# One-hots of 128 slots and four columns in place of 64 slots and eight, without the placing products, in the token search of a mixture-of-experts kernel

### Which function is being tuned?

```python
x = x + 0.5 * ffn(layernorm(x), ...)
x = x + attention(layernorm(x), ...)     # 16 heads, chunks of 128 tokens
x = x + 0.5 * ffn(layernorm(x), ...)

def ffn(h, gate_w, Wg, Wu, Wd, Sg, Su, Sd):          # h: 4096 tokens x 256
    scores = softmax(h @ gate_w.T).T                  # 16 experts x 4096 tokens
    topk_weight, topk_idx = top_k(scores, 512)        # each expert takes 512 tokens
    xg = h[topk_idx]
    g, u = einsum('ecd,eid->eci', xg, Wg), einsum('ecd,eid->eci', xg, Wu)    # i: 1024
    eo = einsum('eci,edi->ecd', gelu(g) * u, Wd) * topk_weight[..., None]
    out = zeros_like(h).at[topk_idx].add(eo)
    return out + gelu(h @ Sg.T) * (h @ Su.T) @ Sd.T
```

### Which lines change?

A slot is now one of 128 partitions and a column one of four, where a slot was one of 64 and a column one of eight. The one-hot of a token has 128 elements in place of 64 and its code four columns in place of eight. The product of both then has the 512 tokens already as 128 partitions by four columns, so the copy to `found`, the two placing products with `ident` and `upper`, and the copy to `placed` go; the indices are made from the product itself after one copy of half of it. In the preparing stage four of the compare steps go, since there are three column bounds in place of seven.

```diff
-HALF = P // 2
-COLS = CAP // HALF
+COLS = CAP // P
...
         sl = slice(k * self.PIECE, (k + 1) * self.PIECE)
-        wide = [P, self.PIECE, HALF]
+        wide = [P, self.PIECE, P]
         dve.tensor_tensor(self.r.ONEHOT[:, sl, :], self.con["slots"].unsqueeze(1).broadcast_to(wide),
...
         for t in range(NT):
-            ins = pe.matmul(bank[0:HALF, 0:2 * COLS], self.r.ONEHOT[:, t, :],
+            ins = pe.matmul(bank[:, 0:2 * COLS], self.r.ONEHOT[:, t, :],
                             self.r.CODE[:, t, :, :].rearrange("p k v -> p (k v)"), start=t == 0, stop=t == NT - 1)
         ins.then_inc(self.found, 1)
 
-    def copy(self, dve, n, bank):
+    def index(self, dve, n, bank, q):
         dve.wait_ge(self.found, n + 1)
-        at_least(dve, self.placed, n)
-
-        dve.tensor_copy(self.r.FOUND[:].rearrange("p h c v -> p c h v"),
-                        bank[0:HALF, 0:2 * COLS].rearrange("p (c h v) -> p c h v", h=2, v=2)).then_inc(self.copied, 1)
-
-    def place(self, pe, n, bank):
-
-        pe.wait_ge(self.copied, n + 1)
-        half = [self.r.FOUND[:, h].rearrange("p c v -> p (c v)") for h in range(2)]
-        pe.matmul(bank[:, HALF:HALF + COLS], self.con["ident"][0:HALF, :], half[0], start=True, stop=False)
-        pe.matmul(bank[:, HALF:HALF + COLS], self.con["upper"], half[1], start=False, stop=True).then_inc(self.placed, 1)
-
-    def index(self, dve, n, bank, q):
-        dve.wait_ge(self.placed, n + 1)
-        dve.tensor_copy(self.r.PLACED[:].rearrange("p c v -> p (c v)"), bank[:, HALF:HALF + COLS]).then_inc(self.read, 1)
-        dve.wait_ge(self.read, n + 1)
-        dve.scalar_tensor_tensor(self.r.IDX[q][:], self.r.PLACED[:, :, 1], float(P), self.r.PLACED[:, :, 0], ALU.mult,
+        found = bank[:, 0:2 * COLS].rearrange("p (c v) -> p c v", v=2)
+        dve.tensor_copy(self.r.ROW[:], found[:, :, 0]).then_inc(self.hit, 1)
+        dve.wait_ge(self.hit, 2 * (n + 1))
+        dve.scalar_tensor_tensor(self.r.IDX[q][:], found[:, :, 1], float(P), self.r.ROW[:], ALU.mult,
                                  ALU.add).then_inc(self.idx_ready, 1)
...
-            if k in (4, 5):
-                for c in range(2, 5) if k == 4 else range(5, COLS):
-                    rc.step(dve.scalar_tensor_tensor(COL[:], RANK, float(c * HALF + 1), COL[:], ALU.is_ge, ALU.add))
+            if k == 4:
+                for c in range(2, COLS):
+                    rc.step(dve.scalar_tensor_tensor(COL[:], RANK, float(c * P + 1), COL[:], ALU.is_ge, ALU.add))
...
-                    if u == 3 and not final:
-                        fd.copy(dve, e, TP[0])
...
-            pe.wait_ge(fd.read, x)
+            pe.wait_ge(fd.idx_ready, x)
...
-                    if u == 3 and not final:
-                        fd.place(pe, e, TP[0])
...
-        self.ONEHOT = m.sb("onehot", [P, NT, HALF], BF16)
-        self.FOUND = m.sb("found", [HALF, 2, COLS // 2, 2])
-        self.PLACED = m.sb("placed", [P, COLS // 2, 2])
+        self.ONEHOT = m.sb("onehot", [P, NT, P], BF16)
+        self.ROW = m.sb("found_row", [P, COLS])
```

More of the change, by code:

```diff
@@ L279, in __init__ @@
         self.con, self.r = con, r
-        self.made, self.hit, self.found, self.copied, self.placed, self.read, self.idx_ready = (
-            m.sem(n) for n in ("onehot_made", "code_hit", "found", "found_copied", "placed", "placed_read", "idx_ready"))
+        self.made, self.hit, self.found, self.idx_ready = (
+            m.sem(n) for n in ("onehot_made", "code_hit", "found", "idx_ready"))
     def code(self, dve, x, n):
@@ L289, in code @@
                           ALU.is_equal).then_inc(self.hit, 1)
-        dve.wait_ge(self.hit, n + 1)
+        dve.wait_ge(self.hit, 2 * n + 1)
         dve.tensor_tensor(self.r.CODE[:, :, :, 0], self.r.HIT[:], self.con["row"].unsqueeze(2).broadcast_to(wide),
@@ L679, in tensor @@
                 fd.find(pe, 0, RP[0])
-            if k == AT_FIND + 1:
-                fd.place(pe, 0, RP[0])
             if k == AT_TURN:
                 r.wait_gathered(pe, 0, 1)
-                pe.wait_ge(fd.read, 1)
+                pe.wait_ge(fd.idx_ready, 1)
                 for c in range(DC):
@@ L754, in step @@
                                         RP[0][:].rearrange("p (t b e) -> p e b t", b=NB, e=E)))
-                rc.step(dve.tensor_scalar(COL[:], RANK, float(HALF + 1), None, ALU.is_ge))
-            if k in (4, 5):
-                for c in range(2, 5) if k == 4 else range(5, COLS):
-                    rc.step(dve.scalar_tensor_tensor(COL[:], RANK, float(c * HALF + 1), COL[:], ALU.is_ge, ALU.add))
+                rc.step(dve.tensor_scalar(COL[:], RANK, float(P + 1), None, ALU.is_ge))
+            if k == 4:
+                for c in range(2, COLS):
+                    rc.step(dve.scalar_tensor_tensor(COL[:], RANK, float(c * P + 1), COL[:], ALU.is_ge, ALU.add))
             if k == 5:
                 rc.step(dve.tensor_copy(r.COL[:].rearrange("p e t -> p (e t)"), COL[:]))
-                rc.step(dve.scalar_tensor_tensor(RANK, COL[:], -float(HALF), RANK, ALU.mult, ALU.add))
+                rc.step(dve.scalar_tensor_tensor(RANK, COL[:], -float(P), RANK, ALU.mult, ALU.add))
                 rc.step(dve.tensor_scalar(r.SLOT[:].rearrange("p e t -> p (e t)"), RANK, 1.0, None, ALU.subtract))
@@ L770, in step @@
             if k == AT_FIND:
-                fd.copy(dve, 0, RP[0])
-            if k == AT_FIND + 1:
                 fd.index(dve, 0, RP[0], 0)
@@ L1989, in _ @@
             output(NC - 1)
-CONSTANTS = [("ident", (P, P), F32), ("same", (P, P), F32), ("prior", (P, P), F32), ("slots", (P, HALF), BF16),
-             ("cols", (P, COLS), BF16), ("upper", (HALF, P), F32), ("row", (P, 1), F32), ("tile", (P, NT), F32),
+CONSTANTS = [("ident", (P, P), F32), ("same", (P, P), F32), ("prior", (P, P), F32), ("slots", (P, P), BF16),
+             ("cols", (P, COLS), BF16), ("row", (P, 1), F32), ("tile", (P, NT), F32),
              ("unit", (P, 1), F32), ("bits", (P, ROUNDS + 1), U32),
@@ L2043 @@
         "prior": ((p[:, None] % E == p % E) & (p[:, None] < p)).astype(f),
-        "slots": np.tile(np.arange(HALF), (P, 1)).astype(ml_dtypes.bfloat16),
+        "slots": np.tile(np.arange(P), (P, 1)).astype(ml_dtypes.bfloat16),
         "cols": np.tile(np.arange(COLS), (P, 1)).astype(ml_dtypes.bfloat16),
-        "upper": np.eye(HALF, P, HALF, dtype=f),
         "row": p.astype(f)[:, None],
```

### What did one profiled run look like?

The page is one execution under the profiler, slowest core; times in us unless marked ns, Lnnn a source line. Parts: engine busy times, 40 slices in busy tenths (PEclk is TensorE's granted clock), DMA queues, the critical chain, the costliest instruction groups (busy, mean ns, idle before and its releaser), DMA issues. The chain is left out here.

```text
span 2064.5 us, 35964 instructions
## 1 busy us (share of the span) xinstructions
PE 1916.9 (93%) x12476; PEld 1696.7 (82%) x12476; DVE 1425.1 (69%) x3036; ACT 776.1 (38%) x1356; POOL 443.7 (21%) x353
## 2 busy tenths in 40 slices
PE   5999999999999994799999994999999999999996
PEld 4888888888888883698999983787888888888885
DVE  6775767777677763777777655676676777767763
ACT  6323333333333331344444434533333333333331
POOL 0001232323323232011111110000133232322322
PEclk9999999999999997899999996999999999999998
DMA  7423454444435432734554405522444454443531
GB/s 230 112 35 65 111 126 109 116 122 107 123 105 123 116 84 70 183 107 128 142 139 115 114 28 174 158 28 55 111 109 124 105 124 114 113 125 101 124 103 21
DMA packets 154366, 227.09 MB, mean 110 GB/s; under 512 B 23892, under 2 KB 102292, under 8 KB 154004
## 3 DMA queue, kind: packets, MB, share of 16 engines
q1 hardware_dynamic: 120804, 182.51, 30.9%
q0 software_dynamic: 33024, 43.01, 12.3%
q10 hardware_dynamic: 432, 0.20, 0.1%
HBM read 170.09 MB, written 63.44 MB: 113 GB/s over the span
## 5 line engine op out<-in xcount | busy, mean ns | idle before, releaser
L117 PE MATMUL f_bank<-f_xth,f_w_part 128*128 128x512 f32 x2560 | 871.1, 399 | 0.0
L117 PEld LDWEIGHTS f_bank<-f_xth,f_w_part 128*128 128x128 f32 x2560 | 482.2, 188 | 97.6
L117 PEld LDWEIGHTS f_bank<-f_w_part,f_h_part 128*128 128x128 f32 x3840 | 503.8, 189 | 45.8 <-ACT f_xn_or_y L1096 10.4
L117 PE MATMUL f_bank<-f_w_part,f_h_part 128*128 128x256 f32 x3840 | 517.3, 285 | 12.1 <-DVE f_h_part L385 7.7
L117 PE MATMUL f_bank<-f_xtl,f_w_part 128*128 128x512 f32 x1280 | 503.3, 393 | 0.0
L362 ACT ACTIVATE f_x_or_hidden<-f_bank 128x512 f32<-128x512 f32 x320 | 192.1, 600 | 679.8 <-PE f_bank L117 679.7
L369 DVE TENSOR_TENSOR f_x_or_hidden<-f_x_or_hidden,f_bank 128x512 f32<-128x512 f32 x320 | 219.3, 685 | 296.3 <-ACT f_x_or_hidden L362 165.0
L117 PEld LDWEIGHTS f_bank<-f_xtl,f_w_part 128*128 128x128 f32 x1280 | 241.3, 189 | 37.4
L931 DVE TENSOR_TENSOR f_w_part<-f_w_raw,f_w_part 128x768 fp32r<-128x768 f32 x248 | 236.2, 953 | 36.6 <-ACT f_w_part L889 36.5
L385 DVE TENSOR_TENSOR f_h_part<-f_x_or_hidden,f_h_part 128x512 fp32r<-128x512 f32 x320 | 221.4, 692 | 29.8 <-ACT f_h_part L378 13.3
L889 ACT ACTIVATE f_w_part<-f_w_raw 128x768 fp32r<-128x768 f32 x248 | 209.2, 844 | 0.0
(11 more groups left out here) (205 smaller groups left out, 1928.3 us busy)
## 6 DMA issues: line engine op xcount, KB each, us to landing
f_w_raw<-in_expert_w SPq DMA_DIRECT2D x248, 384.0 KB, 3.1
at_k_stack<-k_rows SPq DMA_DIRECT2D x189, 64.0 KB, 2.5
at_q_stack<-q_rows SPq DMA_DIRECT2D x21, 512.0 KB, 7.5
table<-f_xn_or_y SPq DMA_DIRECT2D x16, 512.0 KB, 4.6
q_rows<-at_q_part SPq DMA_DIRECT2D x32, 256.0 KB, 2.7
k_rows<-at_k_part SPq DMA_DIRECT2D x32, 256.0 KB, 9.4
f_x_or_hidden<-in_x SPq DMA_DIRECT2D x8, 512.0 KB, 5.7
x_after_ffn<-f_xn_or_y POOLq DMA_DIRECT2D x8, 512.0 KB, 6.3
```

What stands on the lines that cost most here:

```text
L117: ins = pe.matmul(out, lhs[a], rhs[b], start=first and n == 0, stop=last and n == 2, skip_group_check=True)
```

### What were the times without the change?

| | |
|---|---|
| time, median of 3 (lowest to highest) | 2070.64 us (2067.86 to 2072.8) |
| the profiled execution, its own time | 2066.33 us |
| its span in the profile | 2064.5 us |
| PE busy (matmul) | 1916.9 us (93%) |
| PEld busy (weight load) | 1696.7 us (82%) |
| DVE busy | 1425.1 us (69%) |
| ACT busy | 776.1 us (38%) |
| POOL busy | 443.7 us (21%) |
| mean granted clock of TensorE | 0.973 of full speed |

### Did it help?

Run time went down by 0.58%.

| | before | changed |
|---|---|---|
| time, median of 6 (lowest to highest) | 2069.58 us (2067.0 to 2072.8) | 2057.25 us (2056.39 to 2060.27) |
| ratio, 95% interval | | 0.9942 (0.993 to 0.9955) |
| the profiled execution | 2066.33 us | 2057.16 us |
| its span in the profile | 2064.5 us | 2055.4 us |
| DVE busy | 1425.1 us | 1471.1 us |

The kernel became 12 us (0.6%) faster, where 33 us slower was forecast. The clock is the same.

A forecast was written before the change was run, and what follows sets the result against it. TensorE was taken to bound the expert loop; 1.0 (wait) + 0.7 (finding products) - 0.6 (placing products) = 1.1 us for each of 30 searches, 33 us, and nothing in the preparing stages: 2103 us, range 2074 to 2111 us.

The forecast's parts named there:

- The finding products: The 32 finding products of a search in the expert loops: 57 ns apart in place of 34, 0.7 us more.
- The sum of columns: Spacing of products on TensorE: loaded and multiplied columns taken one after the other, 34 ns for 64 and 16.
- The rival: Loading 128 columns takes half of the 34 ns for a pair: about -0.1 us each search, 2067 us; chance 0.2.
- The wait in unit 1: Down products of unit 1 in the expert loops: doubled one-hot pieces make TensorE wait about 1.0 us.
- The length of the pieces: One-hot pieces on VectorE: each piece of 512 elements, 0.69 us, grows by about 0.53 us when doubled.
- unit 0: Expert loop's unit 0: one-hot growth, less what the code saves, falls into VectorE's 1.23 us wait for ScalarE.
- The placing products: The placing products in the expert loops go, which saves about 0.6 us a search with the switch.
- The preparing stages: The stages outside the expert loops: nothing that counts was expected to change there.

### Why the kernel became faster, and why the prediction was wrong

**The main cause.** The kernel became 12 us faster because, for each search of an expert's tokens, two gains on TensorE outweigh one loss, and because the preparing stages have the gains without the loss. A unit's length is taken from the start of its down products to the next unit's. In the expert loops the two placing products are gone (4.94 to 4.21 us, 0.73 us less); the 32 finding products with a load of 128 columns are shorter than those with 64 (5.51 to 5.10 us in the kernel before with this load alone changed, 0.41 us less); and TensorE waits for VectorE, whose one-hot pieces in unit 1 are twice as long (0.85 us in that unit, and 0.10 in the next, 0.95 us more). The 0.10 is taken as the wait's, since that unit is 5.20 us long in the changed kernel and 5.11 where the wait was removed. The sum is -0.19 us, and the period of an expert fell by 0.18 us, from 36.63 to 36.45. Over the experts of both layers that makes 4.9 us in the two traces. About as much comes from the preparing stages, told below.

The median times are 12.3 us apart, the two profiled spans 9.1 us. Of these, the 15 periods of each layer make 2.4 and 2.5 us. The stretch up to the transposes of the first gathered rows makes 2.8 us in the first layer, and from the last transposes of that layer to the first ones of the second 1.2 us. The last 0.3 us comes behind the last search.

**The finding products: the step that failed.** The prediction took the 34 ns between them as 64 loaded plus 16 multiplied columns in sequence and extended it to 128 plus 8, 57 ns, 0.7 us more a search. Measured: 26 ns. With nothing changed in the kernel before but the load's width, from 64 to 128 columns, the time fell from 2069.2 to 2055.4 us; with 96 columns it rose to 2075.1 us. The spacing was 35, 44 and 26 ns at 64, 96 and 128 columns, so the cost grows from 64 to 96 and drops at the full 128. Whether 8 or 16 columns are multiplied made no difference (0.82 us to the next unit in both kernels). From +0.7 to -0.41 is 1.1 us a search, 33 us over the 30 searches of the loops: most of the 46 us between the 2103 us forecast and the 2057 us measured. Most of the rest is the 5 us of the preparing stages and, by an estimate from the lengths of the units, 4 us for the placing products. The Trainium skill (TensorE: Matmul & The Clock Gate, section Weight-path perf modes) says that loads of weights that are not FP32 take the fast path when they number 128; the three widths agree with it. Of the 0.41 us, the spacing makes 0.29; some 0.09 us is a shorter step from the down products to the first finding product (1.45 us for 1.54), which came with 96 columns too.

**The sum of columns was no law even below 128.** In the changed kernel with every product split in two of 64 loaded and 8 multiplied columns, into alternate halves of the partitions, 64 products took 1.11 us, 17 ns each, where columns in sequence would be 30 ns. One spacing that happened to equal 80 columns at 2.4 GHz was read as a mechanism. That kernel took 2067.1 us, 10 us more than the changed one, which is what the wide load is worth there.

**The rival** that the prediction named, a fast load at 128 columns with about -0.1 us a search and 2067 us, was the right mechanism. Its size was taken as half the 34 ns; the spacing came to three quarters of it (26 ns), but the placing products gave more than was booked, and the period fell by 0.18 us. Its time is 10 us too long, about half of that for the preparing stages, at which it too put nothing.

**The wait in unit 1: right.** The prediction said that the low part of unit 1's hidden values had 0.1 us to spare and that doubled one-hots would make TensorE wait about 1.0 us. The first weight load there started 0.11 us behind the end of the low part before; now weight loads stand idle for 1.19 us ahead of it in one expert (the products for 0.76 us), and by the lengths of the units the wait costs 0.95 us. With one of the two pieces moved a unit later, and the finding products with it, the period fell by 0.97 us and the time from 2057.3 to 2030.7 us. The length of the pieces was right too: 1.2 us for 1024 elements, against 0.69 + 0.53 forecast. And as forecast, unit 0 absorbed its growth: VectorE's wait for ScalarE there went from 1.23 to 0.57 us.

**The placing products: right in kind, small by a fifth.** Booked at 0.6 us, they were worth 0.73: putting two such products back, without the copy, raised the time from 2057.3 to 2079.0 us, 21.7 us for 30 of them. The start of the first to the start of the next unit is 0.54 us, but the switches to and from them cost as well, about 0.09 us ahead (they start 1.54 us after the down products, where the next unit alone starts after 1.45) and the rest behind, and are seen only when the whole unit is compared with one that lacks them.

**The preparing stages: called nothing, gave about 5 us.** Two things were left out. First, the search for each layer's first expert is made there, and its unit lengths fall too, from 5.51 to 5.10 and from 4.94 to 4.21 us, with no wait to set against them: 1.1 us in each layer. Second, of six compare steps four are gone, one ahead of one unit and three ahead of the next. TensorE's waits before the down products there, 0.60 and 1.35 us before in both layers, became none and 0.67 us in the first layer, none and 1.04 in the second, and these products moved ahead by 1.5 us in the first layer and 1.1 us in the second. The same shifts stand in the traces of all four kernels that have two compare steps, and in neither of the two that have six and a wider load; no run takes out the compare steps alone. That the gain between the last transposes of the first layer and the first of the second is only 1.2 us is no sign against it: the lead over the kernel before fell from 5.1 to 4.25 us ahead of these steps, in a stretch where the traces of the five other kernels, with the same code there, gain up to 2.0 us or lose up to 3.5 us against it.

**What stays open.** The three terms of the loop are measured apart, the cost of 96 columns by one width only. Why a load of 64 or 96 columns costs more than one of 128, and why products into alternate halves of the partitions go 17 ns apart, is not shown by any run.

### What carries over to other kernels?

Before pricing a product with a small moving operand by its columns, look for two spacings that differ in one size; a size that fills the array, as 128 columns of weights, may be a case of its own and cheaper than a part of it. Price a short product in a stream of others by comparing the whole unit with one that lacks it, since the switch belongs to it. Work on an engine with busy time to spare is free only where it doesn't push a result that has 0.1 us of room: here spreading the same VectorE work over one more unit was worth 27 us, more than twice the change itself. Count the searches, or whatever is repeated, in the stages around a loop too: the two first searches and the four fewer steps of each layer gave about as much as the 30 searches in the loops.

### What did the runs show of the hardware?

- bf16 weight loads of 64, 96 and 128 columns with 16 multiplied: products 35, 44 and 26 ns apart at full granted clock (2.4 GHz, 1.00 in these stretches).
- Products of 64 loaded and 8 multiplied columns into alternate halves of the partitions: 17 ns apart, 64 of them in the 1.11 us that 32 of 64 and 16 took into one half.
- Two float32 products of 64 partitions by 128 with 8 columns, between products of other shapes: 0.73 us of TensorE's time, of which 0.54 us lies between the start of the first and the start of what follows.
